# Expert routing on one core: the last tokens' turning and logits start the expert block, batches of 4 and 12 token tiles, result rows fetched in ascending order

## Chip, core and metric

One core of a Trainium2 chip runs the kernel; the other cores are idle. The metric is the device time of one execution in microseconds, the median of three runs. Engines are named as in the profile: PE (TensorE, matmuls and transposes), PEld (its weight loads), DVE (VectorE), ACT (ScalarE), POOL (GpSimd), SP (SyncE, which only issues transfers).

## What is computed

A decoder of two layers on x of 2 x 1024 tokens with 256 values. Each layer has attention, cross attention and a feed-forward part, each added to x and normalised over the 256 values. The change touches the end of the second layer: cross attention, its normalisation, and the experts.

```
x = layernorm(x + cross_attention(x))              # the block before
scores = sigmoid(x @ gate_weight.T)                # 32 experts
sfc = scores + bias
group_scores = sfc.reshape(T, 8, 4).max(-1)        # keep the 4 best of 8 groups
topk_idx = top_k(where(group kept, sfc, 0), 6)     # 6 experts for each token
tw = scores[topk_idx]; tw = tw / tw.sum() * 2.5
routed = sum over the 6 experts of tw * (silu(x @ gate.T) * (x @ up.T)) @ down.T
shared = the same gated form with 256 hidden values, no weight
out = layernorm(x + routed + shared)
```

## The kernel before

Tokens lie in 16 tiles of 128 (`TILES`), in 8 units of two (`UNITS`) and 4 groups of four (`GROUPS`). Everything is float32, which PE takes in two passes, so the trace counts two matmuls for one of the program. Engines run their instructions in the order in which the program lists them for each engine and wait on semaphores. The program is a row of blocks; at the end of a block all engines meet, and none starts the next before all are through.

**The block before, `cross_attend` (L1044).** In a loop over the groups PE makes the attention output of a group (`attend`, L1110), DVE adds it to x (`m.X`) and takes mean and variance (L285 to L291), ACT takes the root (L296), DVE and ACT normalise one tile each (L309, L315). PE then transposes the unit (`norm_turn`, L323) and ACT copies it to `m.XT` (`norm_copy`, L335). With the transposed tokens PE makes the 32 logits of each token of a group (`gate_logits`, L1847). After the last group ACT takes the sigmoid of all logits at once (L1167), and the block ends. SP issues the loads of all expert weights here.

**The expert block, `experts` (L1863).** `BATCHES` splits the 16 token tiles: those of batch 0 are routed first. For a batch DVE picks groups and experts (`route`, L2203) and sets `MASK`. For batch 0 PE counts tokens for each expert (`positions`, L2013), DVE makes from this the row that each (token, expert) pair takes in a buffer in HBM sorted by expert (`places`, `row`, semaphore `listed`), and POOL writes x there: `spread_out` (L1947), one indirect transfer of 128 rows for each token tile and each of the 6 experts. Each expert's rows are filled up to whole tiles of 128 rows. The number of tiles of each buffer is fixed for the worst case (`SLOT_TILES`): 61 and 97 for batches of 5 and 11, 158 in all (`ALL`).

Beside it PE computes the shared experts on all tokens: eight `gate_up(n, g, h)` and four `down(q)`, 8 and 16 matmuls of the trace each, with ACT's `silu(n)` and DVE's `multiply_shared(n)` between them. Into this order PE's and DVE's work for the routing of batch 1 is set by hand: `route(SPLIT, TILES)`, `positions_late` (L2035), `order_late`, `places_late`, `own_tiles_late`, `owners_late`. The first tile can be turned when PE is through with that list and tile 0 has been fetched.

**The tile loop (L2111).** Tiles j = 0 to 157: SP fetches 128 sorted rows (`fetch`, ring of 6), PE transposes them (`turn_x`, L2079), multiplies with the expert's gate and up weights (L2094), ACT and DVE make silu times up, PE transposes (L2101) and multiplies with the down weights (L2107), ACT copies and issues the store back to the sorted buffer (L2172). PE does turn_x two tiles ahead of gate and up, down two tiles behind. The fetch of a batch's first tile waits for all its spreads:

```
if j == FIRST[b]:
    sp.wait_ge(spread[b], 16 * TOP_E * (BATCHES[b][1] - BATCHES[b][0]))
```

POOL, after the spreads of both batches and eight additions of the shared result, brings the rows back with one indirect gather for each pair (`bring_back`, L1952), and DVE adds share times row to x (`take`, L2385). A gather of batch 1 for token tile i waits until the tiles that can hold its rows are stored: all six wait for the same number, `until(n)` (L1874). When a unit is summed, DVE takes its statistics; after the loop ACT loads the table of the root, takes roots, normalises both tiles of all units but the last (`normalise`, L2184), DVE scales, takes the last rows of unit 7 and normalises that unit's first tile. SP stores `out` in five pieces.

Of the kernel before, what the change touches and what calls it, by code (L numbers as in the profile page):

```python
# [22 lines left out]
ALU = mybir.AluOpType  # L23
# [5 lines left out]
P = 128  # L29
# [13 lines left out]
BATCHES = ((0, 5), (5, 16))  # L43
# [1000 lines left out]
def cross_attend(nc, d, m, layer):  # L1044
# [3 lines left out]
    with ExitStack() as scope:  # L1048
# [15 lines left out]
        with nc.Block(no_gpsimd_drain=True) as block:  # L1064
# [26 lines left out]
            def _(t):  # L1091
# [55 lines left out]
            @block.scalar  # L1147
            def _(a):
# [4 lines left out]
                for g in range(GROUPS + 2):  # L1153
# [3 lines left out]
                    if g >= 2:  # L1157
# [7 lines left out]
                if layer:  # L1165
                    a.wait_ge(m.logits, GROUPS)
                    a.activation(m.score[:, :, :], m.PS[:, 0, :].rearrange("p (i e) -> p i e", i=TILES),  # L1167
                                 ACT.Sigmoid).then_inc(m.scored, 1)
# [694 lines left out]
def experts(nc, d, m):  # L1863
# [13 lines left out]
    pairs += [(LAST, i, k) for i in range(*BATCHES[LAST]) for k in range(TOP_E)]  # L1877
# [3 lines left out]
    with ExitStack() as scope:  # L1881
# [28 lines left out]
        gu_done, silu_done, prod_done, down_done, added = (sem(f"shared_{n}") for n in ("gu", "silu", "prod", "down", "added"))  # L1910
        step, stored, narrowed, shares_set = sem("step"), sem("stored"), sem("narrowed"), sem("shares_set")
# [6 lines left out]
        taken, based = sem("taken"), sem("based")  # L1918
# [5 lines left out]
        with nc.Block(no_gpsimd_drain=True) as block:  # L1924
            @block.sync
            def _(sp):
# [13 lines left out]
                for lo, hi in ((0, 2), (2, 4), (4, 6), (6, 7), (7, 8)):  # L1940
                    wait_normed(sp, s, hi)
# [4 lines left out]
            def _(pool):  # L1946
# [37 lines left out]
                for i in range(LATE_TILES):  # L1984
                    tiles_left(until(i))
                    for k in range(TOP_E):
                        bring_back(pairs_until(0) + TOP_E * i + k)

            @block.tensor
            def _(t):  # L1990
# [59 lines left out]

                t.wait_ge(m.shared_loaded, 16)
# [490 lines left out]
```

## Time and profile before

| | |
|---|---|
| median of 3 runs | 943.52 us (941.2, 943.52, 943.87) |
| the profiled execution | 940.12 us, span of the trace 938.3 us |
| PE busy | 754.8 us, 80% of the span |
| DVE, ACT, POOL busy | 640.4, 378.1, 313.0 us |
| last two fifths of the span | PE busy 9 tenths or more in nearly every slice |
| mean granted clock of PE | 0.914 of full speed |

The page gives busy time by engine and line, and the chain that ended last: from the last instruction back to what released it, step by step. A line of the timeline has start, duration, engine, source line, what it writes and reads, the count of merged instructions, and in brackets the idle time before it and its releaser. "Landing" is the time from a transfer's issue to its completion. PEclk is the granted clock: 1.0 is 2.4 GHz, 0.5 is 1.2 GHz.

### The profile page before, as it was taken

Reading aid. Unit: us, or ns where it says so; the run is one execution under the profiler, and the core shown is the slowest. Engines: PE = TensorE matmul, PEld = TensorE weight load, DVE = VectorE, ACT = ScalarE, POOL = GpSimd, SP = SyncE. Lnnn points to the kernel's source line nnn. Section 1 sums busy time; section 2 is a strip of 40 time slices with the busy share of each in tenths; the row PEclk is TensorE's granted clock in tenths of the full one; section 3 lists DMA queues with packets and bytes.
Section 4 is the critical chain, followed back from the end, with each engine's and each line's share of the span. In section 5 each row is a group of like instructions: output and inputs, shape, how many; then the busy total and the mean of one; then the engine's idle time right before and its main releaser. Section 6 shows DMA issues by size and latency. Waiting matters only on the chain. (4 is left out here: it accounts for less than half of the span.)

```text
span 938.3 us, 11922 instructions
## 1 busy us (share of the span) xinstructions
PE 754.8 (80%) x3176; PEld 514.0 (55%) x3176; DVE 640.4 (68%) x1506; ACT 378.1 (40%) x870; POOL 313.0 (33%) x276
## 2 busy tenths in 40 slices
PE   6695869933993687785599687898999999999990
PEld 2343424411441475563355465646888888888880
DVE  4969579899989768483759858555753335646565
ACT  4464340212011255522401243412566666666665
POOL 0620003100311400030015710067777747145664
PEclk9798889975998899797989899799999999999995
DMA  8000000000020105100099709422888768778875
GB/s 295 0 1 0 17 0 0 1 0 0 0 65 25 35 19 178 51 1 0 1 310 410 282 13 398 170 74 102 252 262 265 241 190 262 204 216 244 241 217 179
DMA packets 79001, 122.49 MB, mean 131 GB/s; under 512 B 13112, under 2 KB 63352, under 8 KB 77658
## 3 DMA queue, kind: packets, MB, share of 16 engines
q1 hardware_dynamic: 46450, 75.40, 24.1%
q0 software_dynamic: 9216, 25.18, 8.7%
q10 hardware_dynamic: 23272, 21.15, 6.5%
q8 instruction: 30, 0.49, 0.2%
q14 instruction: 33, 0.27, 0.1%
HBM read 64.81 MB, written 56.89 MB: 130 GB/s over the span
## 5 line engine op out<-in xcount | busy, mean ns | idle before, releaser
L2094 PE MATMUL PS<-EW,ex_xgT 128*128 x632 | 162.7, 380 | 0.3 <-ACT ex_xgT L2154 0.3
L1949 POOL DMA_INDIRECT sorted<-X,ex_row x96 | 99.0, 1031 | 80.0 <-DVE ex_row L2249 51.1
L2371 DVE TENSOR_TENSOR IV<-IV,PS 128x128 f32<-128x128 f32 x158 | 45.4, 287 | 111.6 <-ACT IV L2160 109.2
L2094 PEld LDWEIGHTS PS<-EW,ex_xgT 128*128 128x128 f32 x632 | 107.7, 190 | 8.8 <-issue 0.5
L2107 PE MATMUL PS<-EW,IV 128*128 x316 | 94.0, 380 | 0.3 <-DVE IV L2377 0.3
L2154 ACT ACTIVATE ex_xgT<-PS 128x256 f32<-128x256 f32 x158 | 60.7, 384 | 71.7 <-ACT zeros L2166 68.9
L1957 POOL DMA_INDIRECT IV<-sorted,ex_row x64 | 62.2, 972 | 49.6 <-issue 23.7
L2166 ACT ACTIVATE zeros<-PS 128x256 f32<-128x256 f32 x158 | 60.7, 384 | 24.9 <-PE PS L2107 24.1
L2107 PEld LDWEIGHTS PS<-EW,IV 128*128 128x128 f32 x316 | 59.8, 190 | 8.9 <-issue 0.8
L2079 PE MATMUL PS<-ident,ex_xg 128*128 128x128 f32 x316 | 60.4, 273 | 0.7 <-DMA ex_xg<-sorted 0.6
L437 POOL TENSOR_TENSOR X<-cv_sums 128x1024 f32<-128x1024 f32 x4 | 9.4, 2360 | 142.1 <-PE PS L757 127.3
L2079 PEld LDWEIGHTS PS<-ident,ex_xg 128*128 128x128 f32 x316 | 44.4, 141 | 17.0 <-issue 0.9
L2377 DVE COPY IV<-PS 128x128 f32<-128x128 f32 x158 | 45.4, 288 | 11.3 <-PE PS L2101 10.6
L331 PE MATMUL PS<-ident,X 128*128 128x128 f32 x160 | 24.8, 287 | 30.4 <-DVE X L309 18.9
L661 DVE SCALAR_TENSOR_TENSOR pj_taps<-pj_padded,cols,pj_taps 128x2048 f32<-128x2048 f32 x12 | 40.5, 3378 | 8.4 <-ACT pj_taps L641 8.2
L809 ACT ACTIVATE cv_z<-PS 128x512 f32<-128x512 f32 x16 | 8.7, 594 | 92.3 <-PE PS L757 88.0
L561 PE MATMUL PS<-XT,pj_w 128*128 128x512 f32 x96 | 45.3, 626 | 0.0
L2160 ACT ACTIVATE IV<-PS 128x128 f32<-128x128 f32 x158 | 43.8, 277 | 3.3 <-PE PS L2094 3.3
L249 PE MATMUL PS<-FW,ident 128*128 128x512 f32 x12 | 11.3, 1094 | 41.1 <-DVE cv_sums L450 24.2
L2101 PE MATMUL PS<-ident,IV 128*128 128x128 f32 x158 | 43.1, 273 | 0.0
L1957 POOL DMA_INDIRECT FW<-sorted,ex_row x32 | 31.3, 977 | 30.2 <-DMA sorted<-zeros 22.3
L285 DVE TENSOR_TENSOR X<-PS,X 128x512 f32<-128x512 f32 x40 | 27.2, 680 | 19.8 <-PE PS L1765 8.2
(413 smaller groups left out, 1627.6 us busy)
## 6 DMA issues: line engine op xcount, KB each, us to landing
ex_xg<-sorted SPq DMA_DIRECT2D x158, 128.0 KB
sorted<-zeros ACTq DMA_DIRECT2D x158, 128.0 KB
sorted<-zeros SPq DMA_DIRECT2D x1, 12800.0 KB, 54.5
EW<-in_experts SPq DMA_DIRECT2D x8, 1536.0 KB, 22.0
sorted<-zeros SPq DMA_DIRECT2D x1, 8192.0 KB, 27.0
XT<-in_xT SPq DMA_DIRECT2D x4, 512.0 KB, 8.4
X<-in_x SPq DMA_DIRECT2D x4, 512.0 KB, 5.5
FW<-in_forward SPq DMA_DIRECT2D x1, 1536.0 KB, 12.3
```

Source lines behind the costliest of these rows:

```text
L561: ins = t.matmul(m.PS[:, n % 4, :], W[:, k, c * P:(c + 1) * P], m.XT[:, k, g * BANK:(g + 1) * BANK], start=k == 0, stop=k == KD - 1)
L1949: pool.indirect_dma_start(m.sorted[b][:, :], bass.IndirectOffsetOnAxis(ap=row[:, i, k:k + 1], axis=0), m.X[:, i, :], None).then_inc(spread ...
L1957: pool.indirect_dma_start(yg(n), None, m.sorted[b][:, :], bass.IndirectOffsetOnAxis(ap=row[:, i, k:k + 1], axis=0)).then_inc(fetched[n % G ...
L2079: ins = t.transpose(m.PS[:, XB + j % 2, k * P:(k + 1) * P], XG[:, j % RING, k * P:(k + 1) * P], m.ident[:, :])
L2094: ins = t.matmul(m.PS[:, GB + j % 2, 0:D], XGT[:, j % 2, k, :], weights_of(j, k * D), start=k == 0, stop=k == KD - 1)
L2101: t.transpose(m.PS[:, TB + j % 2, 0:P], HG[:, j % 2, :], m.ident[:, :]).then_inc(h_turned, 1)
L2107: t.matmul(m.PS[:, DB + j % 2, 0:D], HGT[:, j % 2, :], weights_of(j, 2 * D), start=True, stop=True).then_inc(downed, 1)
L2154: a.activation(XGT[:, j % 2, :, :], m.PS[:, j % 2, 0:KD * P].rearrange("p (k t) -> p k t", k=KD), ACT.Copy).then_inc(x_ready, 1)
L2160: a.activation(SG[:, j % 2, :], m.PS[:, 2 + j % 2, 0:P], ACT.Silu).then_inc(silued, 1)
L2166: a.activation(Y[:, j % STORES, :], m.PS[:, 6 + j % 2, 0:D], ACT.Copy).then_inc(y_ready, 1)
L2371: v.tensor_tensor(HG[:, j % 2, :], SG[:, j % 2, :], m.PS[:, 2 + j % 2, P:2 * P], ALU.mult).then_inc(h_ready, 1)
L2377: v.tensor_copy(HGT[:, j % 2, :], m.PS[:, 4 + j % 2, 0:P]).then_inc(hT_ready, 1)
```

## The change

It has four parts.

1. In `cross_attend` of the second layer the logits of groups 0 to 2 are made ahead of the next units' transposes and go to bank 1; units 6 and 7 are no longer transposed there, nor copied, and the logits of group 3 and the sigmoid are gone from it. PE ends with two matmuls of 512 columns whose result is not used (`warm_up`).
2. `experts` begins on PE with the transposes of units 6 and 7, then `gate_up(0)`, then the logits of group 3; on ACT with the sigmoid of groups 0 to 2, the two copies to `m.XT`, three narrow copies and the sigmoid of group 3. `route` of batch 0 needs the first sigmoid alone.
3. Batches of 4 and 12 token tiles (55 and 103 tiles of the sorted buffers, 158 as before); `positions_late` follows `gate_up(4)` and no longer `down(1)`, `owners_late` stands ahead of `down(3)`; on DVE the mask of batch 1 is written ahead of `multiply_shared(4)`, and later multiplications stand further back.
4. The six rows of a token tile of batch 1 are fetched from the lowest expert up, each with a bound of its own on the stored tiles (`until_pair`): 5 tiles earlier for the first of the six, the same as before for the last. After the loop ACT takes seven roots at once, DVE normalises the first tiles of units 0 to 3 between its last additions, and the statistics of tile 14 are taken before the scales.

```diff
-BATCHES = ((0, 5), (5, 16))
+BATCHES = ((0, 4), (4, 16))
...
-                    if 1 <= g <= GROUPS:
-                        for u in (2 * g - 2, 2 * g - 1):
-                            norm_turn(t, m, s, u, turn_banks)
-                    if layer and g >= 2:
+                    if layer and 2 <= g <= GROUPS:
...
-                        gate_logits(t, m, g - 2, 0)
+                        gate_logits(t, m, g - 2, 1)
+                    if 1 <= g <= GROUPS - layer:
+                        for u in (2 * g - 2, 2 * g - 1):
+                            norm_turn(t, m, s, u, turn_banks)
+                if layer:
+                    warm_up(t, m, 2, W[:, 0:4, :])
...
-    until = lambda n: FIRST[LAST] + TOP_E * (n + 1) + EXPERTS - 1
+    until_pair = lambda n: FIRST[LAST] + TOP_E * (pairs[n][1] - SPLIT + 1) + EXPERTS - 1 - pairs[n][2]
...
+                for u in last_units:
...
+                            ins = t.transpose(turned[:, k, i, :], m.X[:, 2 * u + i, k * P:(k + 1) * P], m.ident[:, :])
+                    ins.then_inc(rows_turned, 1)
                 t.wait_ge(m.shared_loaded, 16)
                 gate_up(0, 0, 0)
+                t.wait_ge(columns_set, 2)
+                gate_logits(t, m, GROUPS - 1, 1)
...
                 positions()
+                t.wait_ge(m.scored, 2)
                 gate_up(1, 0, 1)
...
                 gate_up(4, 2, 0)
+                positions_late()
                 gate_up(5, 2, 1)
                 down(1)
-                positions_late()
...
                 down(2)
+                owners_late()
                 down(3)
-                owners_late()
...
+                scores(0, GROUPS - 1)
+                for n, u in enumerate(last_units):
+                    a.wait_ge(rows_turned, n + 1)
+                    a.activation(m.XT[:, :, 2 * u * P:(2 * u + 2) * P], m.PS[:, 4 + u % 2, :].rearrange("p (k t) -> p k t", k=KD),
+                                 ACT.Identity).then_inc(columns_set, 1)
...
+                scores(GROUPS - 1, GROUPS)
...
+                v.wait_ge(m.scored, 2)
                 route(SPLIT, TILES)
+                order_late()
                 multiply_shared(5)
-                order_late()
-                multiply_shared(6)
-                places_late()
+                places_late(lambda: multiply_shared(6))
+                own_tiles_late()
                 multiply_shared(7)
-                own_tiles_late()
...
+                finish_takes(max(done, pairs_until_unit(UNITS - 2)), len(pairs) - TOP_E)
+                last_stats(0)
                 for u in range(UNITS - 1):
                     norm_scale(v, dve, s, u)
-                finish_takes(pairs_until_unit(UNITS - 2), len(pairs))
-                norm_sum(v, dve, m, s, UNITS - 1, None)
+                for u in range(4):
+                    take(len(pairs) - TOP_E + u)
+                    norm_first(v, m, s, u)
+                finish_takes(len(pairs) - TOP_E + 4, len(pairs))
+                last_stats(1)
```

On PE, from the last attention output of the cross attention (L1123) over the block's end (the two branches) to the first matmuls of the shared experts (L1998); before:

```order
L1123 MATMUL PS<-x_val,x_wT 128x256 x4
L331 MATMUL PS<-ident,X 128x128 x8
L1851 MATMUL PS<-gate,XT 128x32 x8
L331 MATMUL PS<-ident,X 128x128 x8
L1851 MATMUL PS<-gate,XT 128x32 x16
L1064 UNCONDITIONAL_BRANCH
L1989 UNCONDITIONAL_BRANCH
L1998 MATMUL PS<-XT,EW 128x512 x4
L2019 MATMUL PS<-ones,ex_mask 32x1 x5
L2022 MATMUL PS<-ex_below,ex_tiles 128x160
```

and now (L331 and L2057 are the transposes, L1849 the logits, L249 the unused matmuls, L2000 `gate_up`, L2021 the count):

```order
L1123 MATMUL PS<-x_val,x_wT 128x256 x4
L1849 MATMUL PS<-gate,XT 128x32 x8
L331 MATMUL PS<-ident,X 128x128 x8
L1849 MATMUL PS<-gate,XT 128x32 x8
L249 MATMUL PS<-x_w,ident 128x512 x2
L1064 UNCONDITIONAL_BRANCH
L1991 UNCONDITIONAL_BRANCH
L2057 MATMUL PS<-ident,X 128x128 x8
L2000 MATMUL PS<-XT,EW 128x512 x4
L1849 MATMUL PS<-gate,XT 128x32 x8
L2021 MATMUL PS<-ones,ex_mask 32x1 x4
```

Eight transposes and eight logits left the old block and stand on both sides of `gate_up(0)` in the new one; eight logits went away from behind them too, to a place ahead of the transposes.

On PE, from the end of `positions_late` to the first fetched tile; before (L1998 `gate_up`, L2009 `down`, L2049 `owners_late`, L2079 the turning):

```order
L2043 MATMUL PS<-ex_mask,ex_before 128x352
L1998 MATMUL PS<-XT,EW 128x512 x8
L2009 MATMUL PS<-EW,FW 128x256 x16
L2049 MATMUL PS<-ident,ex_own 1x128
L2079 MATMUL PS<-ident,ex_xg 128x128 x4
```

and now (L2043 and L2045 end `positions_late`):

```order
L2043 MATMUL PS<-ex_mask,ones 128x32
L2045 MATMUL PS<-ex_mask,ex_before 128x384
L2000 MATMUL PS<-XT,EW 128x512 x4
L2011 MATMUL PS<-EW,FW 128x256 x8
L2000 MATMUL PS<-XT,EW 128x512 x8
L2011 MATMUL PS<-EW,FW 128x256 x8
L2051 MATMUL PS<-ident,ex_own 1x128
L2011 MATMUL PS<-EW,FW 128x256 x8
L2090 MATMUL PS<-ident,ex_xg 128x128 x4
```

`positions_late` now has three `gate_up` and three `down` behind it, where it had two and two, and the row of `owners_late` comes ahead of the last `down`.

On DVE, the end of the program; before (L2385 `take`, L309 the first tile of unit 7 normalised):

```order
L301 RECIPROCAL ln_rstd<-ln_std 128x2
L302 SCALAR_TENSOR_TENSOR ln_shift<-ln_mv,ln_rstd 128x2
L2385 SCALAR_TENSOR_TENSOR X<-FW,ex_share,X 128x256 x4
L2385 SCALAR_TENSOR_TENSOR X<-IV,ex_share,X 128x256 x8
L288 BN_STATS ln_st<-X 128x6 x2
L291 BN_AGGR ln_mv<-ln_st 128x2 x2
L301 RECIPROCAL ln_rstd<-ln_std 128x2
L302 SCALAR_TENSOR_TENSOR ln_shift<-ln_mv,ln_rstd 128x2
L309 TENSOR_SCALAR X<-X,ln_rstd,ln_shift 128x256
```

and now, from the last of four alternating pairs of `take` (L2409) and normalising (L309) on:

```order
L2409 SCALAR_TENSOR_TENSOR X<-IV,ex_share,X 128x256
L309 TENSOR_SCALAR X<-X,ln_rstd,ln_shift 128x256
L2409 SCALAR_TENSOR_TENSOR X<-IV,ex_share,X 128x256 x2
L2441 BN_STATS ln_st<-X 128x6
L2442 BN_AGGR ln_mv<-ln_st 128x2
L301 RECIPROCAL ln_rstd<-ln_std 128x2
L302 SCALAR_TENSOR_TENSOR ln_shift<-ln_mv,ln_rstd 128x2
L309 TENSOR_SCALAR X<-X,ln_rstd,ln_shift 128x256
```

Twelve additions behind the scales became six, four of them with the normalising of a unit's first tile behind each.

## Rows read from the trace of the kernel before

**Rows 1.** the chain of waits in order of time, round the start of the last block (start us, us, what)

```profile
604.90 6.51 PE PS L1998 x8
...
614.89 1.20 POOL sorted L1949
...
653.15 2.42 DMA sorted<-X,ex_row
```

**Rows 2.** stretches: us, busy (x) of PE, PEld, DVE, ACT, POOL, PEclk, DMA share, GB/s

```profile
597.00:611.00 14.00, 13.00 (x42) 9.29 (x40) 4.77 (x41) 4.57 (x8) 0.00 (x0) 0.51 0.01 3
...
652.00:655.00 3.00, 3.00 (x9) 2.36 (x7) 0.48 (x1) 0.00 (x0) 2.39 (x3) 0.50 0.36 128
...
658.00:917.00 259.00, 257.69 (x1422) 224.08 (x1421) 135.91 (x442) 159.68 (x474) 160.23 (x158) 1.00 0.79 235
```

**Rows 3.** timeline, PE, end of the attention block: start us, us, engine line op out<-in xcount [idle before]

```profile
592.42 1.87 PE L1851 MATMUL PS<-gate,XT 128*128 128x32 f32 x16
...
596.06 1.17 PE L331 MATMUL PS<-ident,X 128*128 128x128 f32 x8 [1.77 <-DVE X L309]
...
597.02 6.88 PE L1851 MATMUL PS<-gate,XT 128*128 128x32 f32 x32
```

**Rows 4.** timeline, ACT and DVE, from the attention block into the expert block

```profile
597.88 1.28 ACT L1167 ACT_TABLE_LOAD   x1
...
605.15 0.33 DVE L2207 TENSOR_TENSOR ex_biased<-score,ebias 128x160 f32<-128x160 f32 x1
...
609.89 0.33 DVE L2235 TENSOR_TENSOR ex_mask<-IV 128x160 bf16<-128x160 f32 x1
...
650.64 0.20 DVE L2249 TENSOR_SCALAR ex_row<-ex_place 128x66 uint32<-128x66 f32 x1
```

**Rows 5.** timeline, PE, the shared experts

```profile
616.62 7.13 PE L1998 MATMUL PS<-XT,EW 128*128 128x512 f32 x16
...
623.59 3.62 PE L2009 MATMUL PS<-EW,FW 128*128 128x256 f32 x16
...
651.48 5.41 PE L2009 MATMUL PS<-EW,FW 128*128 128x256 f32 x16 [2.57 <-DVE FW L2317]
```

**Rows 6.** POOL's spreading line: all of it, to landing, and the part from 667.5 to 686.9

```profile
L1949 POOL DMA_INDIRECT sorted<-X,ex_row x96: 965/969/1670, 614.9 to 741.8; - x96
...
DMA to landing us min/median/max: 2.4/2.4/3.1
...
L1949 POOL DMA_INDIRECT sorted<-X,ex_row x12 | 15.8, 1313 | 3.7 <-issue 3.7
```

**Rows 7.** timeline, PE, turning of fetched tiles 0 and 1, 61, and 157

```profile
657.85 0.94 PE L2079 MATMUL PS<-ident,ex_xg 128*128 128x128 f32 x4 [0.65 <-DMA ex_xg<-sorted]
...
754.93 0.38 PE L2079 MATMUL PS<-ident,ex_xg 128*128 128x128 f32 x2
...
910.93 0.38 PE L2079 MATMUL PS<-ident,ex_xg 128*128 128x128 f32 x2
```

**Rows 8.** timeline and transfers, all engines, after the last tile

```profile
917.11 0.33 ACTq L2172 DMA_DIRECT2D sorted<-zeros  x1
...
918.87 1.21 ACT L296 ACTIVATE ln_std<-ln_mv,eps 128x2 f32<-128x2 f32 x6
...
926.47 2.26 DVE L2385 SCALAR_TENSOR_TENSOR X<-FW,ex_share,X 128x256 f32<-128x256 f32 x4
...
927.17 1.19 POOL L1957 DMA_INDIRECT IV<-sorted,ex_row  x1 [0.30 <-DVE X L2385]
...
928.84 4.41 DVE L2385 SCALAR_TENSOR_TENSOR X<-IV,ex_share,X 128x256 f32<-128x256 f32 x8
...
935.08 0.60 ACT L315 ACTIVATE X<-X,ln_shift,ln_rstd 128x256 f32<-128x256 f32 x1 [0.43 <-DVE ln_shift L302]
...
out<-X SPq DMA_DIRECT2D x2, 256.0 KB, 2.9
...
IV<-sorted,ex_row POOLq DMA_INDIRECT x8, 4.3
```

More of the change, by code:

```diff
@@ L1873, in experts @@
     LATE_TILES = TILES - SPLIT
-    until = lambda n: FIRST[LAST] + TOP_E * (n + 1) + EXPERTS - 1
+    until_pair = lambda n: FIRST[LAST] + TOP_E * (pairs[n][1] - SPLIT + 1) + EXPERTS - 1 - pairs[n][2]
     batch_of = lambda j: max(b for b in range(LAST + 1) if FIRST[b] <= j)
     pairs = [(b, i, k) for b, (lo, hi) in enumerate(BATCHES[:-1]) for k in range(TOP_E) for i in range(lo, hi)]
-    pairs += [(LAST, i, k) for i in range(*BATCHES[LAST]) for k in range(TOP_E)]
+    pairs += [(LAST, i, k) for i in range(*BATCHES[LAST]) for k in reversed(range(TOP_E))]
     pairs_until = lambda b: TOP_E * BATCHES[b][1]
@@ L1983, in _ @@
                     bring_back(n)
[L1984 to L1987, printed above, removed]
+                for n in range(pairs_until(0), len(pairs)):
+                    tiles_left(until_pair(n))
+                    bring_back(n)
             @block.tensor
@@ L2049, in owners_late @@
                     t.matmul(m.PS[0:1, COUNT, 0:P], own[:, 0:1], m.ident[:, :], start=True, stop=True).then_inc(owners, 1)
+                for u in last_units:
+                    turned = m.PS[:, 4 + u % 2, :].rearrange("p (k i t) -> p k i t", k=KD, i=2)
+                    for k in range(KD):
+                        for i in range(2):
+                            ins = t.transpose(turned[:, k, i, :], m.X[:, 2 * u + i, k * P:(k + 1) * P], m.ident[:, :])
+                    ins.then_inc(rows_turned, 1)
                 t.wait_ge(m.shared_loaded, 16)
                 gate_up(0, 0, 0)
+                t.wait_ge(columns_set, 2)
+                gate_logits(t, m, GROUPS - 1, 1)
                 t.wait_ge(narrowed, 3)
@@ L2184, in normalise @@
                 def normalise(u):
-                    if u < UNITS - 1:
+                    if 4 <= u < UNITS - 1:
                         a.wait_ge(s.scaled, u + 1)
                         x = m.X[:, 2 * u, :]
-                        a.activation(x, x, ACT.Identity, bias=s.shift[:, u, 0:1], scale=s.rstd[:, u, 0:1]).then_inc(s.normed_first, 1)
+                        a.activation(x, x, ACT.Identity, bias=s.shift[:, u, 0:1], scale=s.rstd[:, u, 0:1]).then_inc(normed_half, 1)
                     norm_second(a, m, s, u)
-                for u in range(UNITS - 2):
+                for u in range(UNITS - 1):
                     norm_root(a, m, s, u)
-                for u in range(UNITS - 2):
+                for u in range(UNITS - 1):
                     normalise(u)
-                for u in (UNITS - 2, UNITS - 1):
-                    norm_root(a, m, s, u)
-                    normalise(u)
+                norm_root(a, m, s, UNITS - 1)
+                normalise(UNITS - 1)
             @block.vector
@@ L2288, in order_late, with places_late @@
                         dve.chain(v.tensor_tensor(opened[:, n, :], opened[:, n - 1, :], key[:, n - 1, :], ALU.max))
-                def places_late():
+                def places_late(between):
                     slot = V[:, SPLIT:, :]
@@ L2300, in places_late @@
                     dve.chain(v.scalar_tensor_tensor(in_new, flat(slot), 0.0, in_new, ALU.is_ge, ALU.mult))
+                    between()
                     dve.chain(v.tensor_tensor(in_new, in_new, flat(opened[:, 0:N, :]), ALU.add))
@@ L2382, in take @@
                     v.wait_ge(fetched[n % GATHERS], nth(n, GATHERS))
-                    if k:
-                        v.wait_ge(taken, n if b == LAST else n - (BATCHES[b][1] - BATCHES[b][0]) + 1)
+                    if b == LAST and k < TOP_E - 1:
+                        v.wait_ge(taken, n)
+                    elif b < LAST and k:
+                        v.wait_ge(taken, n - (BATCHES[b][1] - BATCHES[b][0]) + 1)
                     v.scalar_tensor_tensor(m.X[:, i, :], yg(n), share[:, i, k:k + 1], m.X[:, i, :],
@@ L2390, in due @@
                     early = min(pairs_until(0), max(0, (j - FIRST[LAST] - LAG) * 4 // 3))
-                    return early + sum(until(n // TOP_E) + LAG + n % TOP_E <= j for n in range(len(pairs) - pairs_until(0)))
+                    return early + sum(until_pair(n) + LAG <= j for n in range(pairs_until(0), len(pairs)))
                 done, summed = 0, 0
```

26 lines of the change are left out of this document (17 added, 9 removed).

## The prediction

> **What bounds the kernel now.** I read the chain of waits first: it says what ended last. From 604.9 on it runs through `gate_up(0)`, POOL's 30 spreads of batch 0, one landing, and then PE's tile loop [rows 1]. So there are three stages to look at: up to the first spread, up to the first turned tile, and the tail.
>
> Before the first spread the clock is the thing to see: from 597 to 611 it is 0.51 of full speed, level 1.2 GHz, after PE had idled 1.77 us ahead of its last transposes [rows 2, 3]. So 32 logit matmuls take 6.88 us where 16 took 1.87, and `gate_up(0)` takes 6.51 us where two of them take 7.13 later [rows 1, 3, 5]. The count of tokens (`positions`) starts at 611.4, behind `gate_up(0)`, though DVE's mask was ready at 610.2 [rows 1, 4]. I call this start X. The first spread follows at 614.9, X+3.5 [rows 1].
>
> Between there and the loop two chains run side by side. POOL issues a spread every 1.32 us (29 intervals from 614.9 to 653.15) and the last lands 2.4 later [rows 1]; fetch and turning bring tile 0 to 657.85 [rows 7]. PE idles 2.57 us and ends its last `down` at 656.9, slowly [rows 5]. Both end within 1 us, so a shorter spread alone would have bought little.
>
> The loop is PE's: 257.7 of 259 us busy at full clock [rows 2]; 96 tiles from 754.93 to 910.93 make 1.625 us each [rows 7]. The second batch is in time: its last spread is issued at 741.8 and lands 2.4 later, a fetch adds 2.3, and PE wants tile 61 at 754.9: 8.4 us to spare [rows 6, 7]. In the tail (E, the last store, at 917.11) the end comes 21.2 us later: DVE makes twelve additions from 926.47, after ACT is through with its normalising [rows 8].
>
> **The change, part by part.**
>
> *Head.* PE's pieces of groups 1 and 3 end at 594.3 in either order [rows 3]; ACT's two copies take 0.5 more, logits of group 2 take 1.9, the two unused matmuls (four in the trace, 0.45 each) 1.8, and the change of blocks 0.4: the expert block starts at 598.8, not 604.9. Gone from the path are 16 logits and the sigmoid, 7 us. ACT there loads the table (1.28), takes the sigmoid (0.5), and DVE routes: 5.07 us for five tiles [rows 4], some 4.5 for four, so the mask comes at 605.1. PE meanwhile: eight transposes 1.1, `gate_up(0)` 3.5, logits 1.9, to 605.2, all at full clock. X = 605.3, 6.1 earlier. Full clock is my choice: PE's longest wait there shrinks from 1.77 us to about 0.6. At half clock these three pieces cost 1.0, 3.0 and 1.8 more; that end is a rival below. The moved copies and narrow copies lie beside `gate_up(0)` and cost nothing; without it they would cost 1.1.
>
> *Start of the loop.* With X known, the spreads start at X+3.35. PE needs from X: `positions` 1.4, seven `gate_up` of 3.49, four `down` of 3.43, and 2.0 for the small pieces: X+41.5, with no idle left, because the last multiplication is no longer late [rows 5]. POOL offers tile 0 at X+3.35 + 23 x 1.32 + 2.4 + 2.3 = X+38.4. PE decides: 646.8, 11 us earlier than 657.85.
>
> *Batch 1's list.* It was complete at X+39.4 (650.84) [rows 4]. `positions_late` no longer waits for one `gate_up` and one `down`: 7.0 off. One more multiplication ahead (0.7), the wait for `gate_up(6)` and its silu (1.3) and twelve tiles for eleven (1.3) come back: X+35.7. POOL wants it at X+35.0 and takes 0.9 to start, so it waits 1.6.
>
> *The second batch of spreads.* There are still 96 spreads, and their 95 intervals took 126.9 us [rows 6]. The last goes out at 605.3 + 3.35 + 126.9 + 1.6 = 737.1, and tile 55 can be turned at 737.1 + 2.4 + 2.3 = 741.8. PE now wants its second batch six tiles sooner and started sooner: 646.8 + 55 x 1.59 = 734.2 (1.59 is the mean from tile 0 to 61 [rows 7]). **PE stalls 7.6 us in mid-loop**, which is what the head's gain turns into. Then 102 tiles of 1.625 lead to 907.5 for tile 157, 3.4 earlier than 910.93. After the stall PE will restart at half clock, as after its 2.57 us of idling: that `down` took 5.41 us, not 3.62, so 1.8 [rows 2, 5]. The bounds are 0 and the 3.0 of `gate_up(0)`; I take 1.8, the row of an idle stretch followed by dense work. E is 1.6 earlier: 915.5.
>
> Of the 126.9 us, 6 are stretches: twelve issues from 667.5 to 686.9 take 1313 ns in the mean where the median is 969 [rows 6], beside DVE's products for the shares. These sit at the start of the loop in both kernels, so I keep them. The Trainium skill (SBUF — State Buffer, Who interferes with whom) says that a DVE instruction with two SBUF inputs contends with a GpSimd instruction that reads SBUF; by that the stretches follow the products wherever they go, and the sum stays. A reading by which they came from the loop's traffic at that time would take up to 6 us off the stall.
>
> *Tail, from E.* After ACT's table (to E+1.85) seven roots end at E+3.2 [rows 8]. DVE does statistics of unit 6, five additions of 0.56 and the statistics of tile 14 by E+2.9, scales by E+4.9, four pairs of addition and normalising (0.85 each) by E+8.3, two additions by E+9.4, statistics, root, scale and normalising by E+11.5; before, that was 935.68 = E+18.6 [rows 8]. ACT is done with its ten tiles at E+8.3. Bounds: 0.6 to 1.1 for a pair, thus 1 us either way. The last gather used to go out at 927.17, E+10.1, the twelfth in a row; its bound still asks for the last tile, but five others leave ahead of it, so it goes at about E+4.2 and lands 4.3 later [rows 8], E+8.5, just ahead of its addition at E+8.9. The last piece of output takes 2.6 to 2.9 behind it [rows 8]: end at E+14.2. **7.0 us off.**
>
> **Sum.** Loop's end 1.6, tail 7.0: 8.6 off the profiled execution's 940.12 us, 931.5. The median of the runs shown, 943.5, is 3.4 above that execution; measured against it I say 934.9.
>
> **Rivals.**
> 1. *The clock falls in the head as before.* The new head still has idle spots, and 32 thin logit matmuls did not bring it up in 6.9 us [rows 2, 3]. Against: the idle spot ahead of the fall is gone. X moves 5.8 later, and all behind it: 940.7.
> 2. *No stall.* The stretches vanish and the list is ready in time: 7.6 off, and the 1.8 of the clock: 925.5. For: the stall is a difference of long sums. Against: the stretches lie beside DVE work that stays.
> 3. *The tail gives half.* The last gather lands late behind the output pieces, or these queue before the last one: 3.5 back, 938.4.
> 4. *Slower: the second spread keeps the stretched pitch.* It is now the critical chain, from X+36 to tile 55. If all its 72 issues ran at 1.31 + 0.31 = 1.62 us instead of 1.34, they would take 20 us more: 955. It decides for slower from 1.50 us on. Against: the median issue is 969 ns [rows 6], and only twelve in a row were stretched.
> 5. *The head doesn't shorten.* The old block is held by something else than the moved work, such as ACT's last normalising. That ends soon after 596.3, so this costs nothing; were it 3 us, 938.
>
> **How the numbers follow.** What a measurement can tell from no change is about 0.3%, 2.8 us. Chances: forecast 0.60, rival 1 0.15, rival 2 0.09, rival 3 0.08, rival 4 0.04, rival 5 0.04. Faster: forecast, rivals 2, 3 and 5, and half of rival 1, less what small errors take from these: 0.85. Same: the rest of rival 1 and a little: 0.09. Slower: rival 4 and a remainder of unknown kind, 0.06. The range is the forecast with its unknown terms (clock 0 to 3.0, tail 1, list and stall 3), half way to rival 2 below and to rival 1 above: 929.0 to 941.5.
>
> **What would show it.** X at 605 and clock 1.0 between 597 and 611; first spread near 608.6; first turned tile near 647; one idle stretch of PE of 7 to 8 us near 734 to 742, released by the fetched tile, with a slow clock behind it; last store near 915; last normalising 11.5 us behind it. No stall, or a tail still of 18 us, would prove the sum wrong even if the total fits.

## The result and the profile after

The changed kernel takes 934.33 us (median of 4 runs, 932.36 to 935.72), the kernel before, run beside it, 942.81 (941.2 to 943.87): ratio 0.9915, 95% interval 0.9893 to 0.9937. In a later comparison: 933.95 against 942.33, ratio 0.9907 (0.9889 to 0.9925). The forecast was 934.9. The profiled execution took 935.67 us and its span is 933.8, only 4.5 below the span of before.

That 4.5 misleads. The attention block that ends with the change, whose first row on POOL was at 560.26 before, begins at 565.33 here, behind code that the change doesn't touch; over the executions profiled in this study that point lies between 559.9 and 565.4. So I measure from points inside: the start of the attention block, X (first `positions`), tile 0 and tile 55 turned, and E (last store).

The windows over head and stall in the changed kernel (us, busy (x) of PE, PEld, DVE, ACT, POOL, then PEclk, DMA share, GB/s):

```profile
597.00:600.00 3.00, 2.17 (x21) 1.96 (x19) 2.72 (x13) 2.31 (x6) 0.00 (x0) 1.00 1.02 430
600.00:603.00 3.00, 3.00 (x9) 1.94 (x9) 0.29 (x1) 0.29 (x1) 0.00 (x0) 0.50 0.34 141
603.00:606.00 3.00, 2.58 (x12) 1.32 (x11) 0.15 (x3) 1.56 (x2) 0.00 (x0) 0.93 0.02 8
606.00:609.00 3.00, 3.00 (x10) 1.33 (x8) 2.38 (x18) 1.59 (x6) 0.00 (x0) 1.00 0.00 0
...
738.00:743.00 5.00, 2.34 (x13) 1.71 (x11) 0.86 (x3) 2.00 (x6) 2.90 (x3) 1.00 0.53 184
743.00:748.00 5.00, 2.84 (x9) 2.39 (x10) 0.29 (x1) 0.57 (x2) 4.76 (x4) 0.54 0.64 187
748.00:753.00 5.00, 5.00 (x24) 4.27 (x23) 1.44 (x5) 2.40 (x8) 5.00 (x5) 0.78 0.24 73
```

Its timeline, PE's and POOL's rows at the fixed points:

```profile
598.63 2.35 PE L1849 MATMUL PS<-gate,XT 128*128 128x32 f32 x16 [0.83 <-ACT XT L337]
600.79 3.26 PE L249 MATMUL PS<-x_w,ident 128*128 128x512 f32 x4
604.47 1.06 PE L2057 MATMUL PS<-ident,X 128*128 128x128 f32 x8 [0.42 <-PEq L1064]
605.37 3.60 PE L2000 MATMUL PS<-XT,EW 128*128 128x512 f32 x8
610.92 0.24 PE L2021 MATMUL PS<-ones,ex_mask 128*32 128x1 bf16 x4 [0.25 <-DVE ex_mask L2254]
614.23 1.20 POOL L1952 DMA_INDIRECT sorted<-X,ex_row  x1 [45.33 <-DVE ex_row L2270]
646.49 1.09 POOL L1952 DMA_INDIRECT sorted<-X,ex_row  x1 [0.76 <-DVE ex_row L2270]
652.86 0.60 PE L2090 MATMUL PS<-ident,ex_xg 128*128 128x128 f32 x4
...
745.16 0.69 PE L2090 MATMUL PS<-ident,ex_xg 128*128 128x128 f32 x2 [4.82 <-DMA ex_xg<-sorted]
748.42 0.63 PE L2090 MATMUL PS<-ident,ex_xg 128*128 128x128 f32 x2
750.91 0.38 PE L2090 MATMUL PS<-ident,ex_xg 128*128 128x128 f32 x2
```

The reader is to see three things. `gate_up(0)` is at full clock, 3.60 us where it took 6.51 [rows 1]; but the clock did fall, at 600 us, within the last 16 logits (2.35 us where 16 took 1.87 [rows 3]), which had waited 0.83 us for ACT's copy. The four records of the unused matmuls ran mostly at half clock (3.26 us), and the clock rose again in them. The POOL spread that waits for batch 1's list shows 0.76 us of idling where 0.30 is usual. And PE stalls 4.82 us ahead of tile 55, released by the fetched tile, with two tiles behind it that take 5.75 us instead of 3.25. The tail, rows of ACT, DVE and POOL:

```profile
919.59 0.33 ACTq L2194 DMA_DIRECT2D sorted<-zeros  x1
924.13 0.48 DVE L2409 SCALAR_TENSOR_TENSOR X<-IV,ex_share,X 128x256 f32<-128x256 f32 x1
924.70 1.07 POOL L1960 DMA_INDIRECT IV<-sorted,ex_row  x1 [0.30 <-issue]
927.74 0.48 DVE L2409 SCALAR_TENSOR_TENSOR X<-IV,ex_share,X 128x256 f32<-128x256 f32 x1 [0.25 <-DMA IV<-sorted,ex_row]
929.66 0.60 ACT L315 ACTIVATE X<-X,ln_shift,ln_rstd 128x256 f32<-128x256 f32 x1 [0.43 <-DVE ln_shift L302]
```

From E (919.59) the last gather goes out 5.1 us later (before 10.1 [rows 8]), its addition starts at E+8.15, the last normalising at E+10.1 (before 18.0) and the span ends at E+14.2 (before 21.2).

All kernels of the study by their fixed points in us, each from one profiled execution; "tile 55" is when the first tile of a second batch that starts there was turned:

| kernel | block to X | X to tile 0 | X to tile 55 | X to E | E to end | median us |
|---|---|---|---|---|---|---|
| before | 51.1 | 46.5 | | 305.8 | 21.2 | 942.8 |
| changed | 45.6 | 41.9 | 134.2 | 308.7 | 14.2 | 934.3 |
| changed, again | 45.6 | 41.9 | 134.2 | 308.9 | 14.1 | 934.0 |
| tail_alone | 49.1 | 46.5 | | 306.4 | 14.3 | 936.0 |
| batches_alone | 51.1 | 48.0 | 140.1 | 315.0 | 21.2 | 951.2 |
| head_late | 47.1 | 46.1 | | 308.7 | 21.3 | 941.4 |
| five_tiles | 46.3 | 46.3 | | 307.1 | 14.1 | 934.4 |
| no_warm_up | 44.9 | 42.0 | 134.4 | 309.7 | 14.4 | 934.6 |
| mask_first | 43.2 | 48.3 | 140.7 | 314.2 | 14.2 | 934.2 |
| late_old | 46.7 | 48.1 | 141.5 | 315.5 | 14.2 | 939.2 |
| shares_late | 46.7 | 41.9 | 131.8 | 305.0 | 14.4 | 933.0 |
| stall_filled | 46.7 | 41.9 | 137.9 | 309.8 | 14.3 | 934.3 |
| fetch_order | 45.6 | 41.9 | 134.3 | 308.7 | 20.7 | 940.5 |
| best | 44.5 | 43.7 | 131.0 | 302.9 | 14.3 | 927.2 |

The column from block to X is not settled by the code alone. Executions whose attention block began near 565 have X 45.6 behind it, those near 561 have 46.7 (shares_late, late_old, stall_filled); the old head has 51.1 near 560 and 49.1 at 564. So the head's gain is 3.5 to 4.4 us between executions that began at about the same time, not the 5.5 of the two first profiles. What separates the new head's 45.6 from its 46.7 is where the clock falls. In stall_filled, whose head is that of the changed kernel, it fell in the first of those 16 logits, right behind the wait:

```profile
594.36 3.30 PE L1849 MATMUL PS<-gate,XT 128*128 128x32 f32 x16 [0.83 <-ACT XT L337]
```

They took 3.30 us for 2.35, and the unused matmuls 3.76 for 3.26.

### The profile page after: what moved, and what is told of

Its sections match the earlier page's. It is cut to its first block and busy times, and to the rows that moved or that the text cites. A ratio compares the mean times of both kernels' runs of the same rounds, so it can differ in the third digit from the quotient of the medians.

```text
span 933.8 us, 12049 instructions
## 1 busy us (share of the span) xinstructions
PE 760.8 (81%) x3179; PEld 517.9 (55%) x3179; DVE 639.3 (68%) x1511; ACT 376.0 (40%) x867; POOL 314.1 (34%) x276
## 5 line engine op out<-in xcount | busy, mean ns | idle before, releaser
L1952 POOL DMA_INDIRECT sorted<-X,ex_row x96 | 98.0, 1020 | 74.7 <-DVE ex_row L2270 46.1
L249 PE MATMUL PS<-FW,ident 128*128 128x512 f32 x12 | 10.7, 1043 | 41.3 <-DVE cv_sums L450 24.4
L331 PE MATMUL PS<-ident,X 128*128 128x128 f32 x152 | 24.3, 292 | 23.8 <-DVE X L309 14.6
```

What stands on the lines that cost most here:

```text
L1952: pool.indirect_dma_start(m.sorted[b][:, :], bass.IndirectOffsetOnAxis(ap=row[:, i, k:k + 1], axis=0), m.X[:, i, :], None).then_inc(spread ...
```

## The experiments

**tail_alone**: the kernel before, with this and what belongs to it.
```diff
-    pairs += [(LAST, i, k) for i in range(*BATCHES[LAST]) for k in range(TOP_E)]
+    pairs += [(LAST, i, k) for i in range(*BATCHES[LAST]) for k in reversed(range(TOP_E))]
...
+                for u in range(4):
+                    take(len(pairs) - TOP_E + u)
+                    norm_first(v, m, s, u)
```


> The kernel before, with the tail of the change and nothing else: descending k in the last batch, a bound for each gather, and the new order of ACT, DVE and SP behind the last tile. Theory: the tail's 7.0 us are independent of the head, so the time is 942.8 - 7.0 = 935.8 us, the last store stays about 357 us behind the start of the second layer's cross attention, and 14.2 us of tail stand behind it instead of 21.2. Rival: the tail was only worth that much because the stall had moved its stores and gathers apart; then half of it, 939.3 us, with the last gather landing later than 8.5 us behind the last store.

936.04 us, ratio 0.9938 (0.9915 to 0.9961): 5.8 us by the ratio, 6.7 by the medians. Its tail is 14.3 us from E. The tail's term holds without the rest, and it is most of what the change brings (the changed kernel has 0.9915).

**five_tiles**: the changed kernel with one line back.
```diff
-BATCHES = ((0, 4), (4, 16))
+BATCHES = ((0, 5), (5, 16))
```


> The changed kernel with batches of 5 and 11 token tiles again. Theory (the small first batch costs more in mid-loop than it gives at the start): POOL now offers tile 0 at X + 3.3 + 29 x 1.3 + 4.4 = X + 45.5 where it was X + 41.9 by PE; PE idles some 4 us ahead of the loop and not at all in mid-loop, so tile 61 comes at X + 143 where the changed kernel has it at X + 134.2 + 9.75 + 2.6 = X + 146.6. 1.5 to 3.5 us faster than the change: 931 to 933 us. Rival (the small batch is what carries the head's gain): the loop starts 4 us later and the end too, 938 us.

934.41 us: no difference, and both theories miss. PE's first turned tile, and the window behind it (columns as above):

```profile
657.99 1.12 PE L2090 MATMUL PS<-ident,ex_xg 128*128 128x128 f32 x4 [2.60 <-DMA ex_xg<-sorted]
658.00:661.00 3.00, 2.63 (x8) 1.71 (x9) 0.00 (x0) 0.77 (x2) 2.13 (x3) 0.52 0.78 260
```

There is no stall in mid-loop, but 2.60 us of idling ahead of the loop, with a clock of 0.52 from 658 to 661 behind it. X to E is 1.6 us shorter than with four tiles, X itself 0.7 later: a stall of 4.8 and its slow tiles are paid back by a loop that starts 4.4 us later and slowly. I had left that slow start out of the sum. With the rest of the change in place, the smaller batch is worth nothing.

**batches_alone**: the same line on the kernel before, the other way.
```diff
-BATCHES = ((0, 5), (5, 16))
+BATCHES = ((0, 4), (4, 16))
```


> The kernel before with batches of 4 and 12 token tiles and nothing else. Theory of the stall: batch 1's list is still complete only at X + 39.4 or a little later, while POOL wants it at X + 35.9, so the second run of spreads ends at X + 3.5 + 126.9 + 5 = X + 135.4 and tile 55 can be turned at X + 139.9; PE starts the loop at about X + 44 and wants it at X + 131.4, so it stalls 8.5 us, plus 1.8 at the slow clock: tile 55 comes 7 to 8 us later than in the kernel before, 950 us (947 to 953). Rival (a smaller first batch is neutral, what it loses in mid-loop it has won at the start): 941 to 943 us.

951.19 us, 8.4 above the kernel before by the medians and 10 by the ratio, 1.0107 (1.0081 to 1.0134). Its rows, POOL's 25th spread and PE's last `down` and tile 55:

```profile
652.53 0.96 POOL L1949 DMA_INDIRECT sorted<-X,ex_row  x1 [6.24 <-DVE ex_row L2249]
652.91 6.64 PE L2009 MATMUL PS<-EW,FW 128*128 128x256 f32 x16 [3.48 <-DVE FW L2317]
751.88 0.69 PE L2079 MATMUL PS<-ident,ex_xg 128*128 128x128 f32 x2 [4.76 <-DMA ex_xg<-sorted]
```

Tile 55 comes at X+140.1, forecast X+139.9: POOL's chain is priced well. The stall is 4.76 us and not 8.5 because the loop starts at X+48.0 and not X+44: PE waits 3.48 us for the last multiplication of the shared experts and does that `down` at half clock. Alone, the new split is 8 to 10 us slower: POOL waits 6.24 us for the old list, and late_old, the next run, shows what the new order of that list is worth.

**late_old**: the changed kernel with the list of the second batch in the old order; `owners_late`, the mask and the products on DVE are back in their old places too.
```diff
-                positions_late()
                 gate_up(5, 2, 1)
                 down(1)
+                positions_late()
...
-                places_late(lambda: multiply_shared(6))
-                own_tiles_late()
+                multiply_shared(6)
+                places_late()
```


> The changed kernel with the old order of the second batch's list: positions_late behind down(1), owners_late behind down(3), the products of the shared experts where they were on DVE. Theory: the list is complete at X + 40 to 41 instead of X + 35.3, POOL stands 5 us longer in front of its 25th spread, and since its chain decides, tile 55 is 5 us later: 939 us (938 to 941), PE's stall 9 to 10 us. Rival (the list has slack because PE's stall has another cause): 934.3 us.

939.17 us, ratio 0.9987 (0.9966 to 1.0007). That is 4.8 us above the changed kernel by the medians; but the kernel before was 1.5 us faster in this comparison, and by the ratios (0.9915 and 0.9907 for the changed kernel) it is about 7. POOL:

```profile
650.08 0.96 POOL L1952 DMA_INDIRECT sorted<-X,ex_row  x1 [8.19 <-DVE ex_row L2270]
```

POOL idles 8.19 us where the changed kernel idles 0.76, and tile 55 comes 7.3 us later behind X, more than the 5 that I gave it. PE's stall is only 6.08 us, since PE itself idled 3.37 us ahead of its last `down` and wants the tile later. The reordered list, the second half of part 3 of the change, is worth 5 to 7 us.

**head_late**: the kernel before with the head and the reordered list, without the split and the tail.


> The kernel before with the move in the head and the new order of the second batch's list, but batches of 5 and 11 and the old tail. Theory: head and tail add up, so the changed kernel with 5 and 11 tiles (934.4) less the tail's 6.7 to 7.0 us leaves 941.2 us, only 1.6 below the kernel before, with POOL's thirty spreads and one landing ahead of the loop and PE idle 2 to 3 us there. Rival (the old tail hid more of the head than that, since its gathers ran longer): 937 to 938.5 us.

941.35 us beside 941.31 of the kernel before, ratio 0.9994 (0.9978 to 1.0011): nothing that can be told from no change. X is about 4 us earlier, but the loop starts at X+46.1, as before, and takes 262.5 us to E against 260.8 in five_tiles and 259.3 in the kernel before. Its rows show where part of that goes. PE idles 2.58 us ahead of tile 0, and the granted clock is 0.71 from 655 to 660; and in the last 17 us ahead of E PE idles 1.9 us, 0.9 more than in the kernel before. What causes the second part isn't shown.

**no_warm_up**: the changed kernel without the unused matmuls.
```diff
-                if layer:
-                    warm_up(t, m, 2, W[:, 0:4, :])
```


> The changed kernel without the unused matmuls at the end of the attention block. Theory: they last from 600.8 to 604.1 at half clock and hold the block open after ACT and DVE are done at 600.6, and the clock rises at 603.8, in them. Without them the expert block starts 3.2 us earlier, its transposes, gate_up(0) and 16 logits run at half clock (1.0, 3.0 and 1.8 us more), and X comes between 1 us earlier and 2.5 us later: 933.5 to 937 us. Rival (the clock would have stayed up by itself): X is 3.2 us earlier at full clock, 931 us. Rival (the clock then stays down through the first seven shared pieces as well): 940 us or more.

934.61 us, the changed kernel's time. PE:

```profile
599.64 1.94 PE L2055 MATMUL PS<-ident,X 128*128 128x128 f32 x8 [0.44 <-PEq L1064]
601.37 1.91 PE L1998 MATMUL PS<-XT,EW 128*128 128x512 f32 x2
606.58 1.87 PE L1847 MATMUL PS<-gate,XT 128*128 128x32 f32 x16
608.37 0.25 PE L2019 MATMUL PS<-ones,ex_mask 128*32 128x1 bf16 x4
```

The block starts 3.0 us earlier behind the attention block's start (36.1 against 39.1), but transposes and `gate_up(0)` together take 7.1 us instead of 4.5: X is 0.7 us earlier. So the unused matmuls buy the clock back at about what they cost.

**mask_first**: no_warm_up, and
```diff
-                gate_up(0, 0, 0)
                 t.wait_ge(columns_set, 2)
                 gate_logits(t, m, GROUPS - 1, 1)
...
                 positions()
...
+                gate_up(0, 0, 0)
```


> The changed kernel without the unused matmuls, and with positions ahead of gate_up(0). Theory: X then follows the mask, 6.1 us behind the start of the expert block, 42.2 us behind that of the attention block instead of 45.6. POOL's chain is 3.4 us earlier; PE has its gate_up(0) still to do, some of it at half clock, and starts the loop at about 90.6 instead of 87.5, so it wants tile 55 at 178.1 and POOL has it at 176.4: no stall in mid-loop and no slow clock behind it. The last store comes 4.4 us earlier: 930 us. Rival (the waits for columns and mask keep the clock at half through gate_up(0) and the pieces behind it): the loop starts 3 to 6 us later still and no stall is left that this could lie in, 933 to 936 us.

934.24 us; ratio 0.9932 (0.9914 to 0.9951) where the changed kernel has 0.9915 and 0.9907. The theory is wrong on one point, on which the rest stood. X did come 2.4 us earlier, but PE and POOL show

```profile
604.74 9.82 PE L1998 MATMUL PS<-XT,EW 128*128 128x512 f32 x16
645.02 1.09 POOL L1950 DMA_INDIRECT sorted<-X,ex_row  x1 [7.54 <-DVE ex_row L2268]
```

Two `gate_up` at a clock that was partly half take 9.82 us, `positions_late` stands behind them, and the list is ready at X+41.6 instead of X+35.3. POOL waits 7.54 us for it, and PE stalls 4.94 us ahead of tile 55. The rival's time (933 to 936) is met, but not by its reason: it had no stall left. **The list hangs on PE's order, not on X**; I had carried it along with X.

**shares_late**: the changed kernel, and
```diff
-                        shares(j)
+                        if j >= SHARES_FROM:
+                            shares(j - SHARES_FROM)
```
with `SHARES_FROM = 46`, and POOL's wait for them ahead of the first gather.


> The changed kernel with the shares' products on DVE begun 46 tiles later (POOL waits for them just ahead of its first gather instead of ahead of its additions). Theory: in the changed kernel POOL's chain from X to its 96th spread decides when tile 55 can be turned, and eight of its issues beside products with two SBUF inputs take 1.09 to 1.69 us instead of 0.97, 3.7 us in all. Moved to tiles 46 to 62, most of them meet no spread: POOL is 2.6 to 3.2 us earlier with its last spread, PE's stall shrinks from 4.8 to about 2 us, and the time is 931 us (930 to 932.5). The long issues, where there still are any, stand beside the products, now at about 732 us. Rival (traffic or the spreads' own rows make the long issues): they stay at 664 to 680 us of the span, the stall stays 4.8 us, 934.3 us. Rival (the products then collide with POOL's additions and the first gathers come late for their additions): 936 us or more, with DVE waiting for a gather near tile 66.

933.0 us in a spread of runs from 926.3 to 935.4, ratio 0.9902 (0.9874 to 0.993). That is just above the range expected, and by the time alone it can't be told from the changed kernel; the rows settle it. In the changed kernel (POOL's spreads, DVE's products):

```profile
663.17 1.09 POOL L1952 DMA_INDIRECT sorted<-X,ex_row  x1 [0.30 <-issue]
664.09 0.95 DVE L2361 TENSOR_TENSOR IV<-IV,ex_c 128x768 f32<-128x768 f32 x1
664.56 1.32 POOL L1952 DMA_INDIRECT sorted<-X,ex_row  x1 [0.30 <-issue]
665.71 0.95 DVE L2363 TENSOR_REDUCE ex_share<-IV 128x24 f32<-128x768 f32 x1
666.19 0.97 POOL L1952 DMA_INDIRECT sorted<-X,ex_row  x1 [0.30 <-issue]
667.35 0.95 DVE L2358 TENSOR_TENSOR IV<-ex_v,ex_place 128x768 f32<-128x768 f32 x1
667.46 1.69 POOL L1952 DMA_INDIRECT sorted<-X,ex_row  x1 [0.30 <-issue]
```

and in shares_late, where all issues between 644 and 731 take 0.97 (the last row is a window, columns as above):

```profile
730.72 0.96 POOL L1953 DMA_INDIRECT sorted<-X,ex_row  x1 [0.31 <-issue]
731.85 0.68 DVE L2354 TENSOR_TENSOR ex_c<-score,ex_den 128x512 f32<-128x512 f32 x1
731.99 1.39 POOL L1953 DMA_INDIRECT sorted<-X,ex_row  x1 [0.30 <-issue]
733.48 0.95 DVE L2359 TENSOR_TENSOR IV<-ex_v,ex_place 128x768 f32<-128x768 f32 x1
733.68 1.59 POOL L1953 DMA_INDIRECT sorted<-X,ex_row  x1 [0.30 <-issue]
739.00 0.44 PE L2091 MATMUL PS<-ident,ex_xg 128*128 128x128 f32 x2 [2.39 <-DMA ex_xg<-sorted]
741.00:745.00 4.00, 4.00 (x24) 3.47 (x22) 3.93 (x7) 2.33 (x7) 4.00 (x3) 1.00 0.63 185
```

The long issues went with the products. An issue beside a product of two SBUF inputs takes 1.09 to 1.69 us, the more the longer the two overlap; one beside the reduction of equal size, which has one such input, takes 0.97. The Trainium skill (SBUF — State Buffer, Who interferes with whom) says that a DVE instruction with two SBUF inputs contends with a GpSimd instruction that reads SBUF, and that one with at most one SBUF input, outside the two-port modes, doesn't; this trace agrees.

Tile 55 comes at X+131.8 (134.2), the stall is 2.39 us, and X to E is 3.7 us shorter. The clock didn't fall behind this shorter stall: it is 1.00 in the window shown and up to E. So stall and clock together give back 4.9 us; what is missing to 3.7 lies elsewhere, 0.4 us near tile 61 and 0.7 at the last stores. The moved products have a price of their own, which the second rival had named: beside POOL's additions four of them take 1.35 to 1.64 us instead of 0.95, and the eight additions take 12.0 us in place of 9.8.

**stall_filled**: the changed kernel with unused matmuls ahead of tile 55.
```diff
+                    if j + 2 == FIRST[LAST]:
+                        t.wait_ge(x_ready, j + 1)
+                        for _ in range(20):
+                            t.matmul(m.PS[:, XB + j % 2, D:2 * D], m.ident[:, :], m.EW[:, 0, 0:D], start=True, stop=True)
```


> The changed kernel with 20 unused matmuls of 128x256 on PE ahead of the turn of tile 55, into a half bank that nothing reads. Theory: the stall costs twice, 4.8 us of waiting and 2.5 us of slow clock behind it (two tiles take 5.75 us instead of 3.25). The unused matmuls take 4.4 us, end before tile 55 arrives, and keep the granted clock at 1.0: the tile is turned at the same time, the two tiles behind it take 3.3 us, and the time is 2.5 us less, 931.8 us. Rival (the clock falls all the same, or falls in the matmuls themselves, which then end late): 934 to 937 us.

934.3 us, so no gain; the rival's time (934 to 937) is met, but by another cause. I mis-sized the filling: each matmul has two records of 0.22, so it took twice the 4.4 us:

```profile
737.36 8.80 PE L2126 MATMUL PS<-EW,ident 128*128 128x256 f32 x40
745.99 0.38 PE L2090 MATMUL PS<-ident,ex_xg 128*128 128x128 f32 x2
747.61 0.38 PE L2090 MATMUL PS<-ident,ex_xg 128*128 128x128 f32 x2
```

Still it measures the term. The granted clock is 1.00 from 733 to 751 us, over the stall and behind it; tile 55 comes 3.7 us later behind X; from there to E it takes 171.9 us against 174.4. So the slow clock behind the stall costs 2.5 us, and X to E is 1.1 longer, which is 3.7 less 2.5.

**fetch_order**: the changed kernel with the gathers in the new order and the old order of ACT, DVE and SP behind the last tile.


> The changed kernel with the new order and bounds of the gathers, but the old order of ACT, DVE and SP behind the last tile. Theory: the two halves of the tail need each other. DVE asks for the scale of unit 6 ahead of the last additions, and ACT takes that root only behind its twelve normalisings, at E + 9.4; so the last additions start there although their gathers landed by E + 8.2, and the last normalising comes at E + 16: the tail is 19 us, not 14.2, and the time 939 us (938 to 940). Rival (the early last gather is the gain): tail of 15 to 15.5 us, 935.5 us.

940.48 us, ratio 0.9978 (0.9966 to 0.9989). ACT's last normalising of its twelve, DVE's last additions, the end:

```profile
927.59 0.58 ACT L315 ACTIVATE X<-X,ln_shift,ln_rstd 128x256 f32<-128x256 f32 x1
928.08 0.28 ACT L296 ACTIVATE ln_std<-ln_mv,eps 128x2 f32<-128x2 f32 x1
928.68 1.67 DVE L2407 SCALAR_TENSOR_TENSOR X<-FW,ex_share,X 128x256 f32<-128x256 f32 x3
930.46 4.41 DVE L2407 SCALAR_TENSOR_TENSOR X<-IV,ex_share,X 128x256 f32<-128x256 f32 x8
936.69 0.60 ACT L315 ACTIVATE X<-X,ln_shift,ln_rstd 128x256 f32<-128x256 f32 x1 [0.43 <-DVE ln_shift L302]
```

The last gather leaves at E+4.4, and DVE starts eleven additions at E+9.4, as expected, behind ACT's root at 928.08. The last normalising starts at E+17.4, not E+16, and the tail is 20.7 us, not 19: of the 7.0 the fetch order alone gives 0.5. The other half alone wasn't run.

**change_again**, the changed kernel as the measure of stall_filled, fetch_order and best:


> The changed kernel itself once more, on the chip on which the next three run, as their measure. 934.3 us again (933 to 936), ratio to the kernel before 0.991 to 0.993; the stall in mid-loop 4 to 6 us.

933.95 us, ratio 0.9907; PE stalls 4.76 us.

**best**: no_warm_up and shares_late together, and the seventh product of the shared experts behind `places_late`.


> The changed kernel with the products of the shares 46 tiles later, without the unused matmuls, and with the seventh product of the shared experts behind the second batch's places instead of between them. Theory: POOL's chain decides, and each of these shortens it: 3.7 us fewer of long issues less some 1 us where products still meet spreads, X 0.7 us earlier, the list 0.4 us earlier. The last store comes 3.5 to 4.5 us earlier than in the changed kernel, PE's stall is 1 to 2 us: 930.5 us (929 to 932), ratio to the changed kernel 0.996. Rival (what is left of the stall drops the clock as deep as a long one and the rest is lost in the head): 932 to 933 us, no better than the late shares alone.

927.22 us (924.36 to 927.86), ratio to the kernel before 0.9842 (0.9825 to 0.986): 6.7 us below the changed kernel beside it, more than I expected. POOL's last spread and its first additions:

```profile
731.46 0.97 POOL L1951 DMA_INDIRECT sorted<-X,ex_row  x1 [0.31 <-issue]
734.15 3.31 POOL L1981 TENSOR_TENSOR X<-X,XT 128x512 f32<-128x512 f32 x2 [1.73 <-DMA sorted<-X,ex_row]
```

No spread of the second batch meets a product any more. The loop starts where it did in shares_late (649.1 us of the span, and the first product follows at 731.8 there), but POOL's first spread is 1.7 us earlier, so its last leaves at 731.46. The loop isn't earlier as well: in this execution, without the unused matmuls, the clock fell once more behind X (0.63 from 609 to 612), and X to tile 0 is 43.7 us where it was 41.9. PE doesn't stall, and its clock stays at 1.00 in the loop: loop to E is 259.2 us, what it was before the change, against 266.9 in the changed kernel again. I had counted only what POOL's chain gains and kept 1 to 2 us of stall; the 2.5 us of slow clock, which go with the long stall, weren't in my sum. How the 6.7 us divide among the three edits isn't measured: alone, no_warm_up and shares_late each showed nothing clear in the median. The moved seventh product did nothing that shows: POOL's 25th spread waits 0.83 us, as in the changed kernel again.

## Why the prediction came out, point by point

- *The head, 6.1 us.* X came 3.5 to 4.4 us earlier between executions that began at about the same time. The step that was too good is the 1.9 us for the logits of group 2 and the 1.8 for the two unused matmuls: they took 2.35 and 3.26 us here, 3.30 and 3.76 in stall_filled, because the clock fell in the logits, after 0.83 us of idling ahead of them. A part of rival 1 did happen, in the place where it costs least. From the start of the block to X I had 45.0 us, and it was 45.6 to 46.7; the rest of the difference to 6.1 is that the old head isn't fixed either (51.1 and 49.1). That `gate_up(0)` runs at full clock was right. X, counted over the whole span, was 610.9, not 605, since the stages ahead ran 5 us later in that execution.
- *Start of the loop, X+41.5 by PE.* Measured 41.9, with 0.47 us of idling ahead of the last `down`: right.
- *The list at X+35.7, POOL waits 1.6.* X+35.3, and 0.46 more than the usual 0.30: right, 1.1 us less.
- *PE stalls 7.6 us.* The mechanism is right, and late_old, batches_alone and shares_late move tile 55 as it says; the size was 4.8. Tile 55 was ready at X+134.2, not X+136.5: 1.1 less at the list, 1.0 less over the 96 issues, and 0.2 less in landing and fetch (4.5 for 4.7). PE wanted it at X+129.4, forecast 128.9.
- *The slow clock, 1.8.* 2.5, measured two ways: by the tiles' pitch, and by stall_filled. The row of `down` that I took follows 2.57 us of idling; behind 2.60 us in five_tiles the loss was 1.5, as the last section says.
- *The tail, 7.0.* Exactly so, 14.2 us from E, but by errors that cancel. The last gather left 0.9 us later than forecast (E+5.1), yet its addition started 3.04 us after it left, where I had given the landing 4.3; so the last normalising ended 0.8 us earlier (E+10.7). The last piece of output then took 3.5 us, not 2.7.
- *The stretches stay.* They did, under the products. I kept both kernels' stretches as a constant, and so missed that in the changed kernel they lie on the critical chain: they were the cheapest thing to take away. Without them X to E is 3.7 us shorter (shares_late), and with X earlier as well nothing of the stall is left (best).
- *Rivals 2 to 5* didn't occur. PE stalled; the tail gave all it should; the pitch behind the stretches was 1.27 us; and the head was shorter. Best, where the stall is gone, is at 927.2, near rival 2's 925.5, but by other edits too.
- *The range.* By its own words its lower end, half way to rival 2, would be 930.2, not 929.0. The measured time lies well inside either.

The sum: 1.6 at E and 7.0 in the tail. By fixed points it is 3.5 to 4.4 in the head, 2.9 lost from X to E, so 0.6 to 1.5 at E, and 7.0: 7.6 to 8.5, where the medians differ by 8.5 and 8.4. That the total fits to 0.1 us is partly luck. The head was some 2 us too good. From X to E the forecast loses 4.4 us and the measurement 2.9: the stall 2.8 shorter, the slow clock 0.7 longer, the tile wanted 0.5 later. These errors nearly cancelled. What the runs add is where the change stands: the tail alone gives 936.0, and head, split and list together only 1.7 more (2.2 by the ratios), which is within what the intervals leave open.

## What to carry to other kernels

When two chains run side by side (PE's tiles, POOL's issues), an earlier start of one is worth only the slack of the other: price every link of the second chain, the lists that it waits for too, from the engine order that makes them, and not from the common start. Look for what stretches the chain that has become critical before shifting its start: here the cheap edit was to delay work of DVE that nobody needed yet. And test a combined edit in its parts, since here one part (the split) loses 8 us or more without the others, and the new order of gathers gives 0.5 of 7.0 us without the new order behind it.

## What I had not expected of the hardware

- A long stall of PE costs more than its length. Behind 4.8 us of idling two tiles ran at a clock of 0.5, 1.2 GHz, and lost 2.5 us. Behind 2.60 us of idling (five_tiles) the clock was 0.52 from 658 to 661, and the loop to E took 1.5 us longer than before the change. Behind 2.39 us (shares_late) the clock stayed at 1.00. But 0.83 us of idling were enough for a fall in the head, where 16 thin logit matmuls stood behind them.
- Executions of the same code reach the same point up to 5 us apart: the start of the second layer's attention block was at 559.9 to 565.4 us. The times of head_late and late_old spread over 6 to 7 us, with clusters near 937, 939 to 940, and 943. I didn't find their cause. A profile's total can't be compared below that size. Its distances from a fixed point can, except that the head's distances move by 1 to 2 us with the place where the clock falls.
- A product of DVE with two SBUF inputs lengthens a POOL spread that starts beside it by up to 0.72 us. No other spread in the loop of these profiles is long. In shares_late such products were themselves long, up to 1.64 us instead of 0.95, beside POOL's additions.
